# Pairwise field products and a tower: tiles of 256, 256, 512, 512, 512 rows, with turns, crosses and weight loads placed anew

**Profiler page.** One profiled execution on the slowest core, in us unless ns is written; L12 is line 12 of the kernel. 1 busy time (PEld: TensorE's weight loads), 2 busy tenths in 40 slices (PEclk: granted clock), 3 DMA queues, 4 the chain that ended last, 5 costly groups with the idle time before them and its releaser, 6 DMA issues.

```text
span 851.6 us, 16354 instructions
## 1 busy us (share of the span) xinstructions
PE 786.5 (92%) x4864; PEld 338.4 (40%) x4864; DVE 614.7 (72%) x556; ACT 574.6 (67%) x4242; POOL 484.1 (57%) x518
## 2 busy tenths in 40 slices
PE   0679898299999999999999999999999999799998
PEld 0446464033433333333333333333333334455556
DVE  0368686288787888997785778897786778567653
ACT  0037895176978877697776767697776767586861
POOL 6777777777777772777777721777734201740000
PEclk9999999699999999999999999999999999899999
DMA  8331111111111110111111100111100000110000
GB/s 312 131 101 29 27 28 27 27 28 27 28 27 29 28 28 10 27 28 28 28 28 28 27 12 6 28 28 27 27 15 16 12 1 6 27 20 1 2 2 1
DMA packets 18543, 27.95 MB, mean 33 GB/s; under 512 B 9021, under 2 KB 9193, under 8 KB 17817
## 3 DMA queue, kind: packets, MB, share of 16 engines
q0 software_dynamic: 16384, 16.81, 10.8%
q1 hardware_dynamic: 1352, 8.53, 2.6%
q10 hardware_dynamic: 720, 1.58, 0.5%
HBM read 26.87 MB, written 0.01 MB: 32 GB/s over the span
## 4 chain that ended last, share of the span: by engine, by line
PE 82%; POOL 8%; issue 5%; DVE 3%; DMA 2%; ACT 1%; DVEq 0%; POOLq 0%
PE proj L677 36%; PE z_ps L706 18%; PE proj L694 12%; POOL rows L422 8%; PE desk_ps L719 6%; PE proj L656 3%; PE desk_ps L740 3%; PE proj L681 2%; DMA rows<-tbl,ids_sb 1%; DVE prod_x L603 1%; PE proj L719 1%; DVE prod L574 1%; DVE prod L590 0%; ACT prod_x L494 0%; PE proj L740 0%
## 5 line engine op out<-in xcount | busy, mean ns | idle before, releaser
L422 POOL DMA_INDIRECT rows<-tbl,ids_sb x512 | 483.4, 944 | 274.1 <-issue 154.6
L494 ACT ACTIVATE prod_x<-prod_x 128x64 f32<-128x64 f32 x2048 | 490.0, 242 | 90.3 <-DVE prod_x L603 90.0
L494 ACT ACTIVATION_READ_ACCUMULATOR prod_x<-prod_x 128x1 f32 x2048 | 385.0, 188 | 0.0
L677 PE MATMUL proj<-vT,w_sb 64*128 64x512 f32 (+1 forms) x1760 | 367.3, 533 | 11.7 <-DVE prod_x L603 4.8
L590 DVE TENSOR_TENSOR prod<-proj,vT 128x1024 f32<-128x1024 f32 (+1 forms) x272 | 317.6, 1201 | 66.4 <-PE proj L677 64.7
L677 PEld LDWEIGHTS proj<-vT,w_sb 64*128 64x128 f32 x1760 | 162.8, 191 | 194.3 <-issue 88.4
L603 DVE TENSOR_TENSOR prod_x<-proj,rows 128x1024 f32<-128x1024 f32 x128 | 155.8, 1217 | 54.7 <-PE proj L694 36.7
L706 PE MATMUL z_ps<-prod,sel 128*32 128x512 f32 (+1 forms) x1840 | 178.4, 515 | 0.0
L694 PE MATMUL proj<-w_sb,vT 64*128 64x512 f32 x512 | 139.9, 623 | 0.0
L481 ACT ACTIVATE v_lone<-vT 64x512 f32<-64x512 f32 (+1 forms) x80 | 43.4, 543 | 78.9 <-DVE vT L557 77.9
L706 PEld LDWEIGHTS z_ps<-prod,sel 128*32 128x32 f32 x1840 | 50.7, 110 | 114.9 <-issue 83.7
(11 more groups left out here) (34 smaller groups left out, 117.9 us busy)
## 6 DMA issues: line engine op xcount, KB each, us to landing
rows<-tbl,ids_sb POOLq DMA_INDIRECT x512, 2.4
w_sb<-w_cols SPq DMA_DIRECT2D x1, 2944.0 KB, 23.0
w_sb<-w_cols SPq DMA_DIRECT2D x1, 1920.0 KB, 15.8
w_sb<-w_cols SPq DMA_DIRECT2D x1, 1408.0 KB, 11.0
w_sb<-w_cols SPq DMA_DIRECT2D x1, 1024.0 KB, 7.3
w_sb<-w ACTq DMA_DIRECT2D x1, 1024.0 KB
w_sb<-w ACTq DMA_DIRECT2D x1, 512.0 KB
w_sb<-w_cols SPq DMA_DIRECT2D x1, 384.0 KB, 3.3
```

The costliest lines, as they stand in the source:

```text
L422: pool.indirect_dma_start(rows[:, turn % GROUP_RING, blk, at:at + EMBED], None, tables[field], bass.IndirectOffsetOnAxis(ap=ids_sb[:, FIRS ...
L494: last = act.activation(x, x, ACT.Copy, accum_out=z_x[:, t % 2, blk, at + p:at + p + 1])
L677: last = pe.matmul(into[:, n, :], lhsT=w_sb[part, W_AT[kind, a, m], :], rhs=vT[part, a, 0:width(t)], start=True, stop=True)
```

**Timings so far.**

| what | value |
|---|---|
| time, median of 3 | 852.85 us (852.8 to 853.18) |
| profiled execution, its own time | 853.44 us |
| its span | 851.6 us |
| TensorE matmul busy | 786.5 us (92%) |
| VectorE busy | 614.7 us |
| ScalarE busy | 574.6 us |
| GpSimd busy | 484.1 us |
| TensorE busy from 0 to 100 us | 62.3 us |
| GpSimd waiting for cross products, in 5 waits | 117.4 us |

**Computes.**

```python
e = jnp.stack([tbl_0[ids[:, 0]], ..., tbl_31[ids[:, 31]]], axis=1)   # 2048 x 32 x 64
p, q = e[:, ids_x, :], e[:, ids_y, :]                                # all pairs i < j
z = jnp.einsum('bpj,bpj->bp', jnp.einsum('bpi,pij->bpj', p, w), q)   # 2048 x 496
h = jnp.concatenate([z, dense_ctx], axis=1)
h = jnp.maximum(h @ W_top1 + b_top1, 0.0)
h = jnp.maximum(h @ W_top2 + b_top2, 0.0)
y = h @ W_top3
```

**Modification.** The tile sizes become 256, 256, 512, 512, 512. In tile 0 turns from the seventh on are put up to two units ahead of the unit that needs them. In tile 1 the crosses start at the first pack of twin 10 and not after pack 1, and the turns of twins 4 and later may stand behind any unit, three units ahead at least. The load of the second part of the pair matrices waits for a turn of tile 0, the later parts for the turn of its fifth twin, and the ids of the later tiles are loaded behind them.

```diff
-TILE_BLOCKS = [2, 4, 4, 4, 2]
+TILE_BLOCKS = [2, 2, 4, 4, 4]
...
-    def first(g):
-        return min(n for n, x in enumerate(COLUMN_UNITS) if x[:2] == ("twin", GROUP * g)) // PACK[t]
-
-    start = {g: first(g) if t == 0 else 1 for g in CROSS}
+    def first(twin):
+        return min(n for n, x in enumerate(COLUMN_UNITS) if x[:2] == ("twin", twin)) // PACK[t]
+
+    start = {g: first(GROUP * g) if t == 0 else first(GROUP * max(CROSS) + 2) if t == 1 else 1 for g in CROSS}
...
-LEAD = 5
+LEAD, SHORT_LEAD = 5, 3
+AHEAD, AHEAD_FROM = 2, 6
...
+    anywhere = [(1, u) for u in range(len(UNITS[1]))]
...
-            spot = max(s for s in ends if place(*s) <= place(t, first) - LEAD and s < limit and s not in turns)
+            spots, lead = (ends, LEAD) if t > 1 or k < GROUP else (anywhere, SHORT_LEAD)
+            spot = max(s for s in spots if place(*s) <= place(t, first) - lead and s < limit and s not in turns)
...
-        spots = [m for m in middles if not any(s in turns for s in ends if m <= s < (t, m[1] + VISIT))][TOWER_FROM:]
+        spots = [m for m in middles if m not in turns and
+                 not any(s in turns for s in ends if m <= s < (t, m[1] + VISIT))][TOWER_FROM:]
...
-                out += [("T", 0, (k,)) for k in range(turned, turned_for(t, x))]
-                turned = max(turned, turned_for(t, x))
+                ahead = max(turned_for(t, y) for y in UNITS[t][u:u + AHEAD + 1])
+                to = max(turned_for(t, x), ahead if ahead > AHEAD_FROM else 0)
+                out += [("T", 0, (k,)) for k in range(turned, to)]
+                turned = max(turned, to)
...
-                out += towers.get((t, u), [])
+                out += [turns[t, u]] if (t, u) in turns else towers.get((t, u), [])
...
+            sp.wait_ge(s_turn, turn_count(0, 1))
+            load_weights(1)
+            sp.wait_ge(s_turn, turn_count(0, 4))
+            for g in range(2, len(W_CUTS) - 1):
+                load_weights(g)
             sp.dma_start(ids_sb[:, first:, :], ids[:, first:, :]).then_inc(s_ids[1], 16)
-            for g in range(1, len(W_CUTS) - 1):
-                load_weights(g)
```

**After the run.** The edit saved 2.3% of the run time.

The changed kernel takes 833.51 us (median of 4, 832.16 to 833.93) where the kernel before takes 852.91 us (median of 4): a ratio of 0.9769, interval 0.9752 to 0.9786, so 19.4 us less. The prediction was 833 us.

What follows compares the result with a forecast made beforehand. TensorE was taken to bound the kernel, busy 786.5 of 851.6 us, so only idle and low-clock time could be gained: 16 + 5 - 1 = 20 us, giving 833 us, range 824 to 843.

Steps and rivals of the forecast that it cites:

- the wait for rows: Entry of tile 1: with 256 rows it needs half the gathers, so the wait moves to tile 2's entry, about 9 us idle.
- The gain for the same amount of work: Up to tile 2's entry: same work done near 248 us, before at 165.5 + 101 = 266 us, so about 16 us.
- the earlier turns and weights: Tile 0: they bring its end from 141 to about 131 us, counted inside the 16 us.
- The wait at its entry: Entry into the last tile: now 512 rows after 512, it has no wait, which saves 5 us.
- a wider tail: End of the kernel, after the last tile, now of 512 rows: costs about 1 us in copies.
- The way to the other side: Tile 0 still ends at 141 us, ring waits add 12 us, last wait kept, tail 2 us: about 857 us; slower 0.07.

**Why the prediction was right.**

The main cause of the measured gain is that the wait for gathered rows at the first tile of 512 rows became shorter: with that tile third and not second, its span fell from 203.0 to 190.0 us, 13.0 us of the 19.9 by which the profiled span fell. The new sizes alone, in the old schedule, gave 15.0 of the 19.4 us of measured time, and all the rest of the change in the old sizes 6.8 us; together that is more than the whole, as both shorten the same wait. Leaving out 32 of the 512 gathers, those of the tile's first rows, brought that tile to 179.9 us in either kernel: the wait for gathers was worth 23.1 us before and 10.1 us after the change.

**What bounds the entry.** The prediction held that the wait for rows would move from the entry of tile 1 to that of tile 2: GpSimd would start tile 1's third group near 125 us, tile 2's second group would land near 248 us, TensorE would be there near 239 us, and about 9 us would be idle. GpSimd started that group at 128.4 us, the last of the 96 gathers from there on was out by 247.9 us and landed at 249.4 us, and the first cross was multiplied at 249.7 us. TensorE stood for 8.6 us, from 242.3 us on. The gain for the same amount of work was forecast at 16 us and measured 15.2 (164.3 + 100.6 - 249.7, in us: the first cross before, the small tile, the first cross after), and 16.3 to the end of that large tile.

**What hangs on tile 0.** By the same sum what follows depends on tile 0's last cross, whose buffer GpSimd needs for the gathers. Three kernels with the new sizes show it, in us:

| kernel | tile 0's last cross ends | tile 2's first cross | time |
|---|---|---|---|
| new sizes alone | 130.9 | 253.0 | 837.63 |
| whole change | 127.6 | 249.7 | 833.51 |
| whole change, loads in the old order | 123.8 | 245.8 | 830.04 |

The 7.1 us between the first and the last are found again at tile 2 (7.2 us) and in the total (7.6 us).

**The step that failed in part.** The prediction let "the earlier turns and weights" bring tile 0's end from 141 to about 131 us. The 141 us had been read from TensorE's first transposes for tile 1; tile 0's last product ended at 136.2 us before and at 133.0 us after, so the step was 3.3 us and not 10. One of its two parts had the wrong sign. The deferred loads bring the first turn from 13.1 to 9.4 us, but then fall on the gathers up to 60 us; with the loads put back in their old order the kernel took 830.04 us, 3.5 us less. The earlier turns give more than the term shows: the kernel with them and the old loads is 7.6 us faster than that with the new sizes alone. The crosses of tile 1 differ between those two as well, but tile 0 ends at 129.2 us against 137.4 us, which is all of the difference, before tile 1 begins.

The miss hardly touched the total because the 16 us had been worked out from the start of GpSimd's gathers, guessed at 125 us, and not from tile 0's end. That guess was 3.4 us early, and its 120 us of gathers lead to 245 us, where the prediction wrote that the rows land near 248; they landed at 249.4. Two slips that partly cancel are luck, and so is an agreement of the total to half a microsecond: the terms were right to about 1 us (16 against 16.3, 4 against 3.3), with 0.3 us more in the other two tiles.

**The last tile.** The wait at its entry was forecast to vanish, for 5 us, less 1 us for a wider tail. The wait is gone: from 600 to 660 us TensorE has no idle time. The second small tile and what follows the last tile took 130.6 us before and 127.3 us after, 3.3 us less where 4 were forecast. Most of the tail is TensorE's own work: the tower's first and second layer took 13.93 and 6.88 us, twice the 7.10 and 3.47 us of the narrow tile. In exchange the second small tile, which now carries the tower of a small tile and not of a large one, takes 100.6 us and not 115.5. Of a cost of 1 us in copies no run shows a part by itself.

**The way to the other side.** The prediction named 857 us for the case that tile 0 still ends at 141 us, GpSimd is held up by a further 12 us while its ring of buffers is full, the last tile's wait stays and the tail costs 2 us. By its own terms that is 853 - (16 - 10 - 12) + 2 = 861 us. It didn't come: tile 0 ended at 133.0 us, the last tile had no wait, and GpSimd's waits for a buffer up to tile 2 were 2.4 and 3.1 us.

**What was learnt against a forecast of ours.** Placing the crosses of tile 2 later as well was expected to remove the 8.6 us, since the trace names a cross product as the instruction that ended the wait (the releaser). It gave 833.97 us, no gain: the turns then waited 3.4 and 3.7 us for their own rows, with the clock at 0.91 from 240 to 300 us, and tile 2 took 192.1 us and not 190.0. The releaser was only the first instruction that needed the late data, and without its need the next one stood. That isn't so by rule: with the old sizes, later crosses and freer turns in the first large tile, whose wait was twice as long, took it from 203.0 to 194.2 us. What sets the two apart was not tested; the turns of tile 2 had kept their old places.

**What to carry to other kernels.**

Where one engine produces data at a fixed rate and another consumes it somewhat slower, order the work so that the producer's lead has grown before the first large tile: put the small tiles first, as here, and read from the trace when the producer will be through, from its interval and the waits of its ring. Before a wait is attacked where it shows, measure a kernel with some of the production left out (gathers dropped, the buffer keeping its old rows), since that tells what the rate costs, which here the releaser's name did not. A load that is put off to spare the start must be followed to where it lands: four loads let go together at 30 us cost 3.5 us more than they saved.

**What the runs showed of the hardware.**

**The gather's rate is that of its issue.** GpSimd takes 0.94 us for each gather of 128 rows of 256 bytes and starts the next 1.25 us after the last, in the full DMA traffic of the fill and outside it alike (15.12 us busy in each 20 us). The traffic shows in the landing alone: 2.4 us is the median, against 7.82 us for the gather started at 41.7 us in the changed kernel and 7.04 us for that at 21.8 us in the kernel before, whose loads all start at once.

So gathers issued by GpSimd land later while loads issued by the sync engine move, although the two are on different queues. The Trainium skill (DMA: Bandwidth & Descriptors, Queues, rings and completion order) says that each DMA engine goes round the queues that have work for it, a whole packet of one before it turns to the next. This case's traces agree so far as they show that the landing grows threefold in a stretch with 268 GB/s in flight; the order of the packets was not looked at.

**The clock has its price behind a wait.** Behind 8.6 us without work the next eight matmul instructions (64 x 64 by 512 columns) took 1.98 us, and 1.09 us where the wait was taken away; the stretch from 240 to 260 us ran at a mean granted clock of 0.83, so part of it at 1.2 GHz and the rest at 2.4 GHz. The low clock is the likely reason why taking the gathers away gave more than the idle time: the large tile became 10.1 us shorter for 8.6 us of idle, and 23.1 us shorter for 18.7 us of idle in the kernel before. (The total fell by 11.8 us in the changed kernel; in the profiled run tile 0 ended 1.9 us earlier as well.) The Trainium skill (TensorE: Matmul & The Clock Gate, What's actually happening) names 1.2 GHz as the level of an idle engine and 2.4 GHz as that of a busy one. The trace agrees: nearly twice the time for the same eight instructions behind the wait.

**The fill isn't the same from run to run.** Tile 0 is the same in the changed kernel, in that with later crosses in tile 2 and in that with fewer gathers for tile 2, and its last product ended at 133.0, 131.3 and 131.0 us. It ended at 137.1 us with the old sizes behind the same tile 0; what set that last one apart was not found. With the old schedule it ended at 136.2, 137.4 and 139.8 us in the kernel before, in that with the new sizes alone and in the kernel before with fewer gathers for tile 1. So a difference of 2 to 3 us in tile 0 between two profiles, such as the 3.3 us above, is of the size of this scatter. The 3.5 us of the loads rest on the times, whose ranges (828.57 to 830.3 and 832.16 to 833.93 us) don't meet.
